# Loading an x tile with 4 DMAs of 1 MB instead of 16 DMAs of 256 KB

## The edit

A tile was loaded by 16 DMAs, each of 32 rows of the batch and 32 features: 32 partitions with one run of 8 KB in each. Partition 32q + b of the slot holds, for batch row 32p + b, the features 32q to 32q + 31, and p counts along the free dimension. Now one DMA takes all four p for one q: 32 partitions with four runs of 8 KB in each. The semaphores count by q instead of by p, and VectorE still waits for all four. Between the halves, all four stores of the slot's output are waited for before the first x DMA is issued; before, the four DMAs of each p waited for one store.

```diff
-            def load_x(half, j, t, p):
-
-                row = (half * TILES + t) * P + p * Q
-                for q in (0, 2, 1, 3):
-                    sp.dma_start(x_tile(half, t)[q * Q:(q + 1) * Q, p * Q:(p + 1) * Q, :],
-                                 x[row:row + Q, bass.ds(j * P + q * Q, Q), :]).then_inc(x_loaded[t][p], 16)
+            def load_x(half, j, t, n):
+
+                row = (half * TILES + t) * P
+                q = (0, 2, 1, 3)[n]
+                sp.dma_start(x_tile(half, t)[q * Q:(q + 1) * Q, :, :].rearrange("b (p d) c -> b p (d c)", p=PIECES),
+                             x[row:row + P, bass.ds(j * P + q * Q, Q), :].rearrange("(p b) d c -> b p (d c)", p=PIECES)
+                             ).then_inc(x_loaded[t][q], 16)
...
                         for p in range(PIECES):
 
                             sp.wait_ge(stored[LAST_T - t][p], stores(half, LAST_J - 1 if t == 0 else LAST_J, LAST_T - t))
+                        for p in range(PIECES):
                             load_x(half + 1, 0, t, p)
...
                 if g == 0:
                     for p in range(PIECES):
-                        dve.wait_ge(x_loaded[t][p], (16 * PIECES) * j + 16 * PIECES * (CHUNKS * half + 1))
+                        dve.wait_ge(x_loaded[t][p], 16 * j + 16 * (CHUNKS * half + 1))
```

More of the change, by code:

```diff
@@ L106, in squeeze_expand_gate_kernel @@
         bn2_ready = sem("bn2_ready")
-        x_loaded = [[sem(f"x_loaded{t}_{p}") for p in range(PIECES)] for t in range(TILES)]
+        x_loaded = [[sem(f"x_loaded{t}_{q}") for q in range(PIECES)] for t in range(TILES)]
         x_turned = sem("x_turned")
```

## The computation

```python
# x (512, 512, 64) float32, W1 (64, 128, 512), W2 (64, 512, 128)
h = einsum('bdc,cid->bci', x, W1) + b1
h = relu((h - m1) * (g1 * rsqrt(v1 + EPS)) + be1)
y = einsum('bci,cdi->bcd', h, W2) + b2
y = (y - m2) * (g2 * rsqrt(v2 + EPS)) + be2
out = sigmoid(transpose(y, (0, 2, 1)))      # (512, 512, 64)
```

## Baseline

| | |
|---|---|
| Median of 3 runs | 865.27 us (860.66 to 866.22) |
| Profiled execution, its own time / span | 867.23 / 865.0 us |
| PE, DVE, ACT, POOL busy | 78%, 77%, 37%, 28% of the span |
| Mean granted TensorE clock | 0.927 |
| x loads | 256 DMAs of 256 KB, median 8.6 us from issue to landing |
| Weight lots | 128 DMAs of 512 KB, median 8.5 us |
| Queue of the loads (q1) | 134.96 MB, 62.9% of 16 DMA engines' span |
| Queue of the stores (q10) | 67.21 MB, 19.8% |
| Chain that ended last | PE 31%, DVE 28%, DMA 21%, SyncE's queue 9% |

### Profiler output for the unedited kernel

The page is one execution under the profiler, slowest core; times in us unless marked ns, Lnnn a source line. Parts: engine busy times, 40 slices in busy tenths (PEclk is TensorE's granted clock), DMA queues, the critical chain, the costliest instruction groups (busy, mean ns, idle before and its releaser), DMA issues.

```text
span 865.0 us, 15166 instructions
## 1 busy us (share of the span) xinstructions
PE 677.3 (78%) x5380; PEld 634.5 (73%) x5380; DVE 667.6 (77%) x940; ACT 316.2 (37%) x422; POOL 241.3 (28%) x134
## 2 busy tenths in 40 slices
PE   1746686875877989999968777577687798999993
PEld 0745675765766989999967666576586698999993
DVE  1839798796999767877759859769699976787773
ACT  1212202201334656666642220220233465565652
POOL 1422321332144142334212330233113423324300
PEclk9969889897999989999989879879899999999997
DMA  9999499599664296979999989969967419697867
GB/s 226 230 243 251 122 230 232 147 254 242 165 155 124 80 305 242 343 278 325 322 378 241 255 268 280 242 150 253 249 154 175 122 56 334 244 318 277 279 266 318
DMA packets 156668, 202.77 MB, mean 234 GB/s; under 512 B 7568, under 2 KB 140240, under 8 KB 140240
## 3 DMA queue, kind: packets, MB, share of 16 engines
q1 hardware_dynamic: 147168, 134.96, 62.9%
q10 hardware_dynamic: 9456, 67.21, 19.8%
HBM read 135.04 MB, written 67.11 MB: 234 GB/s over the span
## 4 chain that ended last, share of the span: by engine, by line
PE 31%; DVE 28%; DMA 21%; SPq 9%; issue 5%; POOL 4%; POOLq 0%; DVEq 0%; ACT 0%
PE bank L295 21%; DMA raw<-L_rec_W 20%; DVE turned L502 15%; DVE h L492 10%; SPq L162 6%; PE bank L258 5%; POOL raw L233 4%; PE bank L281 3%; DVE spread L520 2%; SPq L172 2%; DMA slot<-r_x 2%; PE bank L268 2%; SPq L189 1%; DVE t2p L609 0%; POOLq L56 0%
## 5 line engine op out<-in xcount | busy, mean ns | idle before, releaser
L281 PE MATMUL bank<-turned,wt 128*128 128x128 f32 x2048 | 300.5, 294 | 60.0 <-DVE turned L502 59.9
L281 PEld LDWEIGHTS bank<-turned,wt 128*128 128x128 f32 x2048 | 266.4, 204 | 87.6 <-DVE turned L502 49.7
L372 ACT ACTIVATE wt<-bank 128x512 f32<-128x512 f32 x256 | 152.0, 596 | 434.9 <-PE bank L258 429.9
L502 DVE STREAM_TRANSPOSE turned<-slot 128x512 f32<-128x512 f32 x256 | 273.6, 1070 | 18.1 <-DMA slot<-r_x 17.7
L295 PE MATMUL bank<-wt,h 128*128 128x128 f32 x2048 | 249.1, 277 | 0.0
L295 PEld LDWEIGHTS bank<-wt,h 128*128 128x128 f32 x2048 | 240.1, 194 | 1.9 <-issue 0.2
L258 PE MATMUL bank<-ident,raw 128*128 128x128 f32 x1024 | 166.9, 289 | 90.1 <-POOL raw L233 88.2
L538 DVE TENSOR_TENSOR slot<-bank,spread 128x512 f32<-128x512 f32 x224 | 154.8, 691 | 70.6 <-PE bank L295 70.3
L233 POOL TENSOR_TENSOR raw<-raw,s1t 128x1024 f32<-128x1024 f32 x64 | 120.0, 1899 | 320.1 <-DMA raw<-L_rec_W 307.9
L258 PEld LDWEIGHTS bank<-ident,raw 128*128 128x128 f32 x1024 | 126.0, 149 | 95.5 <-issue 55.1
L233 POOL TENSOR_TENSOR raw<-raw,s2t 128x1024 f32<-128x1024 f32 x64 | 120.6, 1897 | 258.1 <-DMA raw<-L_rec_W 258.1
(11 more groups left out here) (41 smaller groups left out, 23.7 us busy)
## 6 DMA issues: line engine op xcount, KB each, us to landing
slot<-r_x SPq DMA_DIRECT2D x256, 256.0 KB, 8.6
raw<-L_rec_W SPq DMA_DIRECT2D x128, 512.0 KB, 8.5
out<-slot ACTq DMA_DIRECT2D x56, 1024.0 KB, 7.6
out<-spread ACTq DMA_DIRECT2D x8, 1024.0 KB, 6.6
spread<-L_rec_b SPq DMA_DIRECT2D x4, 32.0 KB, 6.8
spread<-L_rec_g SPq DMA_DIRECT2D x4, 32.0 KB, 6.5
spread<-L_rec_be SPq DMA_DIRECT2D x4, 32.0 KB, 6.1
spread<-L_rec_m SPq DMA_DIRECT2D x4, 32.0 KB, 5.7
```

The source lines that it names most:

```text
L281: mm = nc.tensor.matmul(mm_bank[g % MM_BANKS][:, c * P:(c + 1) * P], wt_c[:, g * GC + c, :], turned[g % TURNED][:, c, :], start=True, stop ...
L372: nc.scalar.activation(wt[:, g * BANK:(g + 1) * BANK], banks[g % len(banks)][:, :], ACT.Copy).then_inc(prep_copied, 1)
L502: nc.vector.transpose(turned[g % TURNED][:, :, :].rearrange("p c (s b) -> p c s b", b=Q), blocks[:, g * GC:(g + 1) * GC]).then_inc(x_turne ...
```

## Forecast, written ahead of the run

The prediction took the DMA engines to bound the kernel where x loads, with saved issues worth nothing: 865.3 + 8 (slower x on eight tiles) + 2 (wait between the halves), about 875 us, range 856 to 890.

## On the chip

Change in run time: +3.3%.

With the 1 MB loads the kernel takes 891.41 us (median of 4 runs, 889.79 to 892.66), against 862.96 us (860.23 to 866.22) for the kernel before in the same comparison: +28.45 us, a ratio of 1.0327 with a 95% interval of 1.0279 to 1.0375.

A forecast was written before the change was run, and what follows sets the result against it.

The forecast's parts named there:

- What bounds the kernel there: Where x tiles load: DMA engines at share 1.0; 4.19 MB need about 17.5 us, the 16 issues 7.29 us.
- the saved issues: Per x tile, 12 of 16 issues go, up to 5.5 of 7.29 us; counted as nothing, the queue being full.
- Why x was slow: x loads: seem held by where they are written; each DMA writes 32 partitions and x reaches 240 GB/s, lots over 128 290.
- groups of partitions: x loads: DMAs four times as long change between these a quarter as often; 5% to 12% less rate expected.
- The size: x tiles on the path: +8 to +16 us, taken as 8; with 2 us between the halves, 865.3 becomes about 875 us.
- The cost of one tile: Each x tile on the path: 5% to 12% less rate costs 1 to 2 us.
- The tiles on the path: Chain that ended last: loads of first tiles stand one after another; eight first tiles counted, 1 to 2 us each.
- The extra wait between the halves: Between halves: x load waits for four stores, not one; starts up to 8 us later, counted as 2 us.
- The way to the other side: x loads: small DMAs cost engines something each; 1 MB brings 290 GB/s, about 843 us; faster by over 1% given 0.16.

## Review

### Why the prediction was wrong: it named the cause and made it too small

**The main cause.** The changed kernel is 28.45 us slower (891.41 against 862.96 us), because x arrives at 214 GB/s instead of 242 wherever it moves alone. Not the size of the DMAs does this but their order of places: each stays in 32 partitions four times as long, so the loads change between the lower and the upper 64 partitions a quarter as often. With DMAs of the old size of 256 KB in the changed order, the kernel took 894.99 us with x at 214 to 215 GB/s; with DMAs of 1 MB spread over all 128 partitions it took 791.43 us with x at 375 to 423 GB/s.

**What bounds the kernel there: right.** The forecast said that the DMA engines bound the stretches in which x is loaded and that the saved issues are worth nothing. Issuing a tile fell from 7.29 to 1.93 us, and the next weight lot came later, 24.7 us after the tile's first issue instead of 22.3. In the same order of places, 1 MB DMAs gave 891.41 us and 256 KB DMAs 894.99: the 3.6 us between them are small beside the loss and not clear of noise.

**Why x was slow: right, but not sharp.** The forecast said that x is held by where it is written, and that larger DMAs change between groups of partitions less often. It read this from three rates of the kernel before: 290 GB/s for weight lots over 128 partitions though in runs of 512 bytes, 410 with the stores, 240 for x in 32. Exchanging the order 0, 2, 1, 3 of the groups for 0, 1, 2, 3 in the kernel before gave 881.75 us and 225 GB/s, and a half change with 512 KB DMAs 882.66 us and 225: the half of 64 partitions is what counts. With the order 0, 1, 2, 3 the group of 32 changed as often as before and x was still slower, so "groups of partitions" was right only for groups that change the half. The Trainium skill, "SBUF — State Buffer", section "Door 1: The DMA port swizzle", says that partitions 0 to 63 reach the same 8 of 16 DMA ports as 0 to 31 do, and 64 to 127 the other 8, with a ceiling of about 218 GB/s for 8 ports. The traces agree with that rule: 214 GB/s where the loads stay longest in one half, and up to 423 over all partitions. The 242 GB/s of the kernel before lie above its ceiling for one half, so by the rule transfers into both halves overlapped there for part of the time; no trace shows on which partitions a packet was. That the ports themselves are the cause is the page's account; the runs show the dependence on the half.

**The size: this step failed.** The forecast took "5% to 12% less rate, 1 to 2 us on each of eight tiles on the path: +8 to +16 us, taken as 8". Three things were off:
- The cost of one tile. The rate fell by 28 of 242 GB/s, 11.6%, at the top of the forecast's 5% to 12%. That costs 4.19 MB / 214 minus 4.19 MB / 242 = 2.3 us for each tile, more than the 2 us that the forecast gave to the top of its band (12% less rate is 2.4 us), and its sum took the bottom, 1 us.
- The tiles on the path. A chunk has a first and a second tile, and only the eight first ones were counted; for leaving out the second ones the forecast gave no reason. VectorE was busy for the whole time that a second tile came (8.00 of 8 us, 174 to 182), so its loss delays nobody at once, but it stays in the queue. When the first tile of chunk 3, the last of the chunks 0 to 3, was issued, the lots behind the second tile before it were still moving (280 GB/s or more) for 4.5 us in the changed kernel, to 204, against 1.9 us before, to 191; and the lot behind that first tile came 26.3 us after the issue instead of 21.9, +4.4 us, the loss of two tiles. The spans between the starts of equal pieces of the chain give the sum. They are TensorE's long runs of products of phase 2 (start us, us, what); first the kernel before, then the changed one:

```profile
283.68 15.19 PE bank L295 x136
410.67 15.19 PE bank L295 x136
696.20 15.19 PE bank L295 x136
822.73 28.60 PE bank L295 x256
...
298.11 15.19 PE bank L297 x136
421.82 15.19 PE bank L297 x136
722.91 15.19 PE bank L297 x136
848.16 28.60 PE bank L297 x256
```

Up to phase 2 of the first half 14.4 us are lost (4.5 of them before the first tile of chunk 1 is issued, at 67.71 instead of 63.24 us). From the last long run of that phase 2 to the first of the next 15.6 us are lost. Of these 30.0 us about 3 are the wait between the halves; the other 27 are worth 27 / 2.3, about 12 of the 16 tiles, by this estimate, and not eight.
- The extra wait between the halves was taken at 2 us. Put alone into the kernel before, it made the first load start 7.6 us later (424.64 instead of 417.07), as forecast, and the kernel took 864.86 us against 861.75, so it costs 3 us.

By the same starts phase 2, in which no x is loaded, gave 3.3 us back in the first half (123.7 us instead of 127.0) and 1.3 us in the second. Of the 3.3 us, 2.7 lie between the first two of its long runs of products, 42.7 us apart instead of 45.4: there TensorE's granted clock was 0.50 in the kernel before (322 to 326), with TensorE busy the whole time, and 1.00 in the changed one (336 to 341). Why it differed stays open. The time, 891.41 us, lay 1.4 us above the range of 856 to 890.

**The way to the other side: fell.** It supposed that small DMAs cost something for each, so that 1 MB DMAs would bring x to 290 GB/s. With 1 MB DMAs in 32 partitions x stood at 214 GB/s whether the four runs of a partition lay 4 MB or 128 KB apart in HBM (891.41 and 894.86 us); and cut into 256 KB in the same order of places they left it at 214 to 215. So neither size nor address order had weight.

### What to carry to other kernels

Before merging DMAs, look at whether the stretch is at a DMA share of 1.0: if so, fewer issues buy little (here 3.6 us, not clear of noise), and the order in which the transfers reach the partitions can cost far more (here 20 us for an exchange of two numbers). Compare GB/s between transfers at that share, as the share itself does not tell a slow place from full rate. Here loads with 8 KB runs into 32 partitions were slower than loads with 512-byte runs into 128, and the place was the reason. Such a load should span all 128 partitions, or at least alternate between the lower and upper 64 in small pieces (256 KB was the smallest tried). Where the queue does not drain before the next transfer that someone waits for, count a slower transfer even if the engines are busy while it runs.

### What the runs showed of the hardware that was not expected

- How finely single-half DMAs on one queue alternate matters, step by step: x alone at 242, 225 and 214 GB/s with 256 KB, 512 KB and 1 MB at a time in one half of the partitions, though a DMA share of 1.0 shows in all three.
- The same load over all 128 partitions, four DMAs of 1 MB with one 8 KB run in each partition, moved at 375 to 423 GB/s, so x had been at little more than half of what this queue can take. The kernel with it was 8.3% faster than before, but its layout does not serve the 32x32 transposes, so it does not compute the reference's values; a layout that does both was not tried.
- A DMA share of 1.0 hides the difference, and the length of a packet shows it: 8 KB of x took 633 ns as a median with 1 MB at a time in one half, and 309 ns over all partitions.
- A stride of 128 KB or 4 MB between the 8 KB runs of one partition made no difference (215 and 214 GB/s), at least at this rate.
